# A new order for all five engines in the delta step, with the key staging on ScalarE and the normalisation of x done one step ahead

## What was changed

VectorE's three staging operations of a step become six half-chunk operations on ScalarE (`delta_stage`), the first half staged in the step before. The normalisation of x is cut into centring, rstd and scaling, put one step earlier and spread over the step, with a buffer of its own for the squares. VectorE's ranking treats ties with `is_ge` on parts of one comparison in place of a second comparison and a mask, runs at the end of the step before, and writes the gate in one operation. The split of the expert input reads PSUM. TensorE's expert matmuls, projections and transposes are in a new order. GpSimd does the last output group before the last two expert additions, for which the last mix goes to `y_even`. SyncE's issues are reordered and unrolled. The core of the diff:

```diff
-        squares = sig[:, 2].rearrange("p (j d) -> p j d", j=J)
+        squares = sb("squares", [128, J, D])
...
-        k_now = bank[:, TB, :].rearrange("p (d t) -> p d t", d=HD)
-        nw = bank[:, YB, :].rearrange("p (d t) -> p d t", d=HD)
+        nw, k_now = [[bank[:, at, HD * CH // 2 * part:HD * CH // 2 * (part + 1)].rearrange("p (d t) -> p d t", d=HD)
+                      for at in (TB, YB)] for part in range(2)]
...
+            def moe_finish(n, even=x2):
...
-                tt(x_odd[:], x_odd[:], x2[:], ALU.add).then_inc(odd_added, 1)
+                tt(x_odd[:], x_odd[:], even[:], ALU.add).then_inc(odd_added, 1)
...
             def step1(i, ahead=True, moe=True):
...
-                if not moe:
-                    delta_outputs(i, 0)
-                if ahead:
                     delta_solve(i + 1)
-                if moe:
-                    delta_outputs(i, 0)
-                    moe_add(i - 2, 3)
+                delta_outputs(i, 0)
+                if moe:
+                    moe_add(n, 3)
                 if ahead:
                     delta_queries(i + 1)
+                if moe:
+                    moe_add(n, 5)
                 delta_outputs(i, 1)
-                if moe:
-                    moe_add(i - 2, 5)
-                    moe_finish(i - 2)
                 delta_outputs(i, 2)
+                if moe:
+                    moe_finish(n, y_even)
...
-            def prep_xn(c, first=False):
+            def xn_centre(c):
                 act.wait_ge(x_loaded, 16 * (c + 1))
                 if due(c):
                     act.wait_ge(xn_transposed, c)
...
+            def xn_rstd(c):
+                norm_rstd(xn, square_sum, rstd, c, xn_centred, xn_squared, rstd_log, rstd_ready)
+            def xn_scale(c):
+                norm_scale(xn, rstd, c, rstd_ready, xn_ready)
+            def prep_xn(c):
+                xn_centre(c)
+                xn_rstd(c)
+                xn_scale(c)
...
+            def delta_stage(c, late):
+                if late:
+                    if due(c):
+                        act.wait_ge(step, 4 * NB * c - 1)
+                else:
+                    act.wait_ge(pre, PRE_OPS * (c + 1))
+                    if due(c):
+                        act.wait_ge(step, 4 * (NB * c - NB // 2) - 1)
+                t = slice(HALF * late, HALF * late + HALF)
+                n = slice(NB // 2 * late, NB // 2 * late + NB // 2)
+                nc.scalar.activation(nw[late], wv[:, 0:HD, t], ACT.Copy, scale=-1.0).then_inc(staged, 1)
+                nc.scalar.copy(k_now[late], pin[:, 0, :, t]).then_inc(staged, 1)
+                nc.scalar.copy(prod[:, n, :, HD].rearrange("p n m j -> p m n j"),
+                               wv[:, HD:2 * HD, t].rearrange("p m (n j) -> p m n j", j=BS)).then_inc(staged, 1)
...
                 if moe:
                     moe_expert(n, 0)
-                    if tail:
-                        moe_scale(n - 1, 7, wide=False)
-                    moe_exp(n)
+                if moe and tail:
+                    moe_scale(n - 1, 7, wide=False)
+                delta_stage(i, True)
+                if moe:
                     moe_expert(n, 1)
                 if prep:
-                    prep_xn(c)
+                    prep_xnT(c)
                 if moe:
                     moe_expert(n, 2)
+                delta_turn(i)
+                if far:
+                    xn_centre(c + 1)
+                if moe:
+                    moe_scale(n, 1, wide=False)
                 if prep:
-                    prep_xnT(c)
-                if moe:
-                    moe_scale(n, 1, wide=False)
...
                 if out:
                     out_norm(o)
                 if prep:
-                    prep_sigmoid(c, 0)
+                    prep_sigmoid(c, 1)
+                if out:
...
+                if out:
+                    xf_rstd(o)
+                if moe:
                     moe_scale(n, 3, wide=False)
+                if out:
+                    xf_scale(o)
+                if moe:
...
-                    prep_beta(c)
                 if moe:
                     moe_expert(n, 7)
                 if prep:
+                    prep_beta(c)
+                if far:
+                    xn_rstd(c + 1)
+                if out:
+                    moe_exp(o)
+                if prep:
                     prep_norm(c)
+                if far:
+                    xn_scale(c + 1)
...
-                for e in range(3):
-                    if moe:
-                        moe_expert(n, e, wide=False)
+                if moe:
+                    moe_up(n, 0)
                 if prep:
                     prep_transpose(c)
+                if moe:
+                    moe_down(n, 0, wide=False)
+                    moe_up(n, 1)
+                    moe_up(n, 2)
+                    moe_up(n, 3)
+                    moe_down(n, 1, wide=False)
+                if prep:
+                    prep_project(c, 0)
+                if moe:
+                    moe_down(n, 2, wide=False)
                 if out:
                     out_norms(o)
-                if moe:
-                    moe_expert(n, 3, wide=False)
...
-                    prep_project(c, 0)
-                if moe:
-                    moe_expert(n, 4, wide=False)
+                    prep_project(c, 1)
                 if out:
                     out_project(o)
-                if prep:
-                    prep_project(c, 1)
-                if moe:
-                    moe_expert(n, 5, wide=False)
+                if moe:
+                    moe_down(n, 3, wide=False)
+                    moe_up(n, 4)
                 if prep:
                     prep_project(c, 2)
                 if moe:
+                    moe_up(n, 5)
+                    moe_down(n, 4, wide=False)
                     moe_up(n, 6)
+                    moe_down(n, 5, wide=False)
                 if out:
                     moe_transpose(o)
                 if moe:
-                    moe_down(n, 5, wide=False)
+                    moe_up(n, 7)
+                    moe_down(n, 6, wide=False)
                 if prep:
                     prep_beta(c)
-                if moe:
-                    moe_expert(n, 7, wide=False)
                 if out:
-                    moe_route(o)
+                    moe_route(o, split=True)
                 if prep:
                     prep_norms(c)
                 if moe:
-                    moe_down(n, E - 1, wide=False)
+                    moe_down(n, 7, wide=False)
...
             def delta_take(c, first=False):
-                dve.wait_ge(pre, PRE_OPS * (c + 1))
-                if not first:
-                    dve.wait_ge(step, 4 * NB * c)
-                red(prod[:, :, :, HD].rearrange("p n m j -> p m n j"),
-                    wv[:, HD:2 * HD].rearrange("p m (n j) -> p m n j", j=BS).unsqueeze(4), AX_X, ALU.add).then_inc(taken, 1)
-                ts(nw, wv[:, 0:HD], -1.0, None, ALU.mult).then_inc(taken, 1)
                 if first:
                     nc.vector.memset(hist[:, 0, :, :, BS], 0.0).then_inc(taken, 1)
                 else:
+                    dve.wait_ge(step, 4 * NB * c)
                     dve.wait_ge(o_part, GROUP_OPS * (NG * (c - 1) + 1))
                     red(hist[:, 0, :, :, BS], hist[:, NB, :, :, BS].unsqueeze(3), AX_X, ALU.add).then_inc(taken, 1)
-                nc.vector.tensor_copy(k_now, pin[:, 0]).then_inc(taken, 1)
-                dve.wait_ge(taken, TAKES * (c + 1))
+                dve.wait_ge(taken, c + 1)
...
                         dve.wait_ge(o_part, GROUP_OPS * (NG * (c - 1) + g + 1))
                 if n:
                     dve.wait_ge(step, 4 * (NB * c + n))
-                tt(prod[:, n, :, 0:HD], bc(hist[:, n, :, :, BS], 3, BS), bc(nw[:, :, t], 1, HD),
+                if n in (0, NB // 2):
+                    dve.wait_ge(staged, 6 * c + (5 if n else 2))
+                tt(prod[:, n, :, 0:HD], bc(hist[:, n, :, :, BS], 3, BS), bc(nw[2 * n // NB][:, :, t], 1, HD),
                    ALU.mult).then_inc(step, 1)
...
             def moe_ties(n):
-                dve.wait_ge(route, ROUTE_OPS * n + 4)
-                tt(same, same, bc(lower[:], 1, J), ALU.mult).then_inc(route, 1)
+                dve.wait_ge(route, ROUTE_OPS * n + 3)
+                lp = bank[:, MB, 0:J * E].rearrange("p (j e) -> p j e", j=J)
+                tt(above[:, :, 4:8, 0:4], bc(logit[:, :, 0:4], 2, 4), bc(lp[:, :, 4:8], 3, 4), ALU.is_ge).then_inc(route, 1)
+                for b in (0, 4):
+                    tt(above[:, :, b + 2:b + 4, b:b + 2], bc(logit[:, :, b:b + 2], 2, 2), bc(lp[:, :, b + 2:b + 4], 3, 2),
+                       ALU.is_ge).then_inc(route, 1)
...
+            def moe_weights_now(n):
+                dve.wait_ge(psum_inv, n + 1)
+                if due(EV * n):
+                    dve.wait_ge(odd_scaled, EV * n)
```

(175 more changed lines are left out.)

134 lines of the change are left out of this document (41 added, 93 removed).

## The computation

```python
x = x + delta_rule_attention(layernorm(x))   # 16 heads of 8; the state runs over 512 tokens
x = x + moe(layernorm(x))                    # 8 experts of width 256, the best 2 per token
x = x + linear_attention(x)                  # 16 heads, chunks
x = x + moe(layernorm(x))

def step(S, inp):                            # delta rule, one token
    q_t, k_t, v_t, b_t = inp
    v_new = (v_t - einsum('bhd,bhdm->bhm', k_t, S)) * b_t[..., None]
    S = S + einsum('bhd,bhm->bhdm', k_t, v_new)
    return S, einsum('bhd,bhdm->bhm', q_t, S)

def moe(xt):
    probs = softmax(xt @ Wg); topw, topi = top_k(probs, 2)
    combine = sum(one_hot(topi, 8) * (topw / sum(topw))[..., None], axis=1)
    h = relu(einsum('nd,edf->enf', xt, W1)); y = einsum('enf,efd->end', h, W2)
    return einsum('ne,end->nd', combine, y)
```

## The kernel as it stood

| what | before |
| --- | --- |
| time, median of 3 (lowest, highest) | 980.86 us (978.05, 982.71) |
| profiled execution: time, span | 981.93 us, 980.1 us |
| busy share of the span: PE, DVE, ACT, POOL | 79%, 68%, 54%, 40% |
| chain that ended last: PE, DVE, ACT, issue | 50%, 29%, 8%, 8% |
| second half, 560 to 609 us: PE, DVE busy of 49 us | 47.76 us, 29.64 us |

### Profiler output for the unedited kernel

The page is one execution under the profiler, slowest core; times in us unless marked ns, Lnnn a source line. Parts: engine busy times, 40 slices in busy tenths (PEclk is TensorE's granted clock), DMA queues, the critical chain, the costliest instruction groups (busy, mean ns, idle before and its releaser), DMA issues.

```text
span 980.1 us, 17203 instructions
## 1 busy us (share of the span) xinstructions
PE 770.3 (79%) x5736; PEld 634.5 (65%) x5736; DVE 669.7 (68%) x1476; ACT 524.6 (54%) x1409; POOL 395.6 (40%) x433
## 2 busy tenths in 40 slices
PE   2645156694967859576778899999999999999997
PEld 1424034573756748465666787878787878888786
DVE  1148989888898887989784548484848484747450
ACT  5573446485684846563344836363535353536355
POOL 1075969495876758787343101010101010101012
PEclk9776576797998969997678999999999999999999
DMA  4231121203022030210101000000000000000000
GB/s 147 64 76 47 34 77 35 76 2 100 23 57 63 0 110 0 79 33 11 44 1 44 22 1 23 2 22 0 21 0 12 9 10 11 0 21 1 12 12 12
DMA packets 48589, 32.17 MB, mean 33 GB/s; under 512 B 37664, under 2 KB 38944, under 8 KB 48288
## 3 DMA queue, kind: packets, MB, share of 16 engines
q1 hardware_dynamic: 48544, 31.61, 11.3%
HBM read 18.76 MB, written 12.85 MB: 32 GB/s over the span
## 4 chain that ended last, share of the span: by engine, by line
PE 50%; DVE 29%; ACT 8%; issue 8%; DMA 2%; POOL 1%; SPq 0%; DVEq 0%; ACTq 0%; POOLq 0%
PE bank L1032 16%; PE bank L1171 6%; PE bank L1010 4%; DVE u L1336 4%; PE bank L1012 4%; PE bank L945 4%; PE bank L1011 4%; DVE hist_mem L1603 4%; PE bank L1148 3%; DVE hist_mem L1344 3%; DVE hist_mem L1340 3%; DVE prod_mem L1331 2%; DVE x L1468 2%; PE bank L1183 2%; PE bank L980 1%
## 5 line engine op out<-in xcount | busy, mean ns | idle before, releaser
L1032 PE MATMUL bank<-w,hid 128*128 128x128 f32 x2048 | 268.2, 287 | 62.3 <-DVE x L1468 58.3
L1032 PEld LDWEIGHTS bank<-w,hid 128*128 128x128 f32 x2048 | 259.0, 202 | 77.5 <-issue 33.3
L533 POOL TENSOR_TENSOR x_odd<-x_odd,y_odd 128x512 f32<-128x512 f32 x48 | 63.1, 1315 | 431.3 <-ACT y_odd L732 431.3
L709 ACT ACTIVATE hid<-bank 128x512 f32<-128x512 f32 x256 | 143.8, 600 | 109.8 <-PE bank L1012 106.6
L1010 PE MATMUL bank<-xT_h,w_h 128*128 128x512 f32 x256 | 118.2, 462 | 4.0 <-ACT hid L709 2.6
L1012 PE MATMUL bank<-xT_h,w_l 128*128 128x512 f32 x256 | 103.9, 406 | 0.0
L1011 PE MATMUL bank<-xT_l,w_h 128*128 128x512 f32 x256 | 103.9, 406 | 0.0
L518 POOL TENSOR_TENSOR oq_mem<-hist_mem,q_t 128x384 f32<-128x384 f32 (+1 forms) x96 | 101.9, 1098 | 0.0
L1336 DVE TENSOR_REDUCE u<-prod_mem 128x32 f32<-128x288 f32 x128 | 86.4, 675 | 2.6
L1610 DVE TENSOR_TENSOR prod_mem<-bank,causal 128x1024 f32<-128x1024 f32 x32 | 39.2, 1225 | 54.9 <-PE bank L1148 53.8
L1010 PEld LDWEIGHTS bank<-xT_h,w_h 128*128 128x128 f32 x256 | 50.7, 198 | 32.8 <-issue 15.0
(11 more groups left out here) (164 smaller groups left out, 1453.3 us busy)
## 6 DMA issues: line engine op xcount, KB each, us to landing
s_qkv<-qkv SPq DMA_DIRECT2D x24, 256.0 KB, 3.4
pin<-s_qkv SPq DMA_DIRECT2D x16, 256.0 KB, 2.8
x_in<-in_x SPq DMA_DIRECT2D x8, 256.0 KB, 2.9
q_p<-s_qkv SPq DMA_DIRECT2D x8, 256.0 KB, 2.7
s_o<-o_p SPq DMA_DIRECT2D x8, 256.0 KB, 2.0
o_T<-s_o SPq DMA_DIRECT2D x8, 256.0 KB, 3.0
x_r<-in_x SPq DMA_DIRECT2D x8, 256.0 KB, 3.2
s_x<-x_odd SPq DMA_DIRECT2D x8, 256.0 KB, 2.3
```

What stands on the lines that cost most here:

```text
L709: nc.scalar.activation(hid[:, e % 2, f], bank[:, ZB + f, :], ACT.Relu).then_inc(hid_ready, 1)
L1032: last = nc.tensor.matmul(bank[:, y_bank(e, wide), tokens], hid[:, e % 2, f, tokens], w2[:, e, f], start=(f == 0), stop=(f == FC - 1))
```

## Forecast, written ahead of the run

VectorE's serial recurrence was taken to bound the delta steps, TensorE the second half; 5.9 us over six full steps (about 35 us) plus 2 us in each of the first two gave about 39 us less, 942 us, range 916 to 968.

## Measured

The kernel now needs 4.4% less time.

The changed kernel took 937.75 us (936.11 to 939.41) against 981.26 us for the kernel before (the median of four executions, three of which are in the table above): ratio 0.9557, 95% interval 0.9531 to 0.9582, 43.5 us or 4.4% less. The forecast was 942 us.

What follows compares the result with a forecast made beforehand.

Steps and rivals of the forecast that it cites:

- The sum: Whole kernel: 5.9 us a step over six full steps, plus 2 us in each of the first two, about 39 us.
- Work off VectorE: Delta steps: staging about 2.0 us, split 0.8 and ranking 0.4 leave VectorE's chain, 3.2 us a step.
- everything put into its gaps, work or wait, lengthens the step: Delta steps: VectorE's recurrence is one serial chain, so all 3.2 us of work removed counts in each full step.
- Waits: Delta steps: half of VectorE's 5.4 us waiting for transposed x and an expert's output goes, 2.7 us a step.
- Normalising x a step ahead: Delta steps: takes nearly all of VectorE's 2.91 us wait for x normalised and transposed.
- barely touches: Second half: TensorE sets the pace there and the change hardly affects it; no gain counted.
- The way to the other side: Delta steps: ScalarE waits for GpSimd's solve before staging, TensorE's experts stall 7.9 us a step; 993 us, slower 0.08.
- The forecast's rival: Delta steps: ScalarE's wait for GpSimd's solve costs the 5.9 us saved and 2 us more; 993 us, slower 0.08.

## Review

### Why the prediction was right, and which of its terms were wrong

**What made the gain.** The kernel went from 981.26 to 937.75 us because VectorE, which runs the recurrence in program order, stopped waiting for the other engines in the delta steps: over steps 2 to 6 its waits fell from 28.8 to 4.9 us, 23.9 of the 31.1 us by which these steps got shorter. Two runs separate this from the work that was moved off VectorE. With only the three staging operations put back on VectorE, it was busy 251.98 us in the five steps, nearly as before (253.36), waited 2.0 us, and they took 261.40 us instead of 289.65. With only the staging moved to ScalarE and every order as before, it was busy 246.39 us, nearly as in the changed kernel (245.69), still waited 29.7 us, and they took 284.11 us instead of 258.56. The new order of the engines, with the buffers that allow it, is worth some 26 to 28 us at equal work of VectorE; the work, 3 to 6 us at equal order. TensorE's granted clock rose as well, from 0.88 to 0.93 over these steps, but its busy time did not fall (214.78 and 216.49 us).

**The sum held because errors cancelled.** The forecast had the place of the gain right: VectorE's work and waits in the delta steps. It stood at 39 us less; the medians differ by 43.5, the profiled spans by 42.5. For each of the six steps that run experts (2 to 7) 5.9 us were forecast, 35 in all, and they gave 36.0: 31.1 in steps 2 to 6 and 4.9 in step 7. That these are so close is luck: in steps 2 to 6 the work gave 1.5 us a step in place of 3.2, and the waits 4.8 in place of 2.7. Elsewhere the first two steps gave -0.4 us in place of 4, the transition to the second half 2.9 and the second half 4.0 in place of nothing.

**Work off VectorE: the term was too large.** 3.2 us a step were counted, all on the chain. VectorE's busy time fell by 1.5 us a step (7.7 in five). The staging, counted with 2.0 us in each of eight steps, cost 4.0 us in all when put back. Part of the saving was taken back by three small operations beside GpSimd (the selection of experts went from 470 to 1547 ns), together 10.8 us in five steps, 2.2 a step, for which the forecast had no term. But time given back to VectorE need not shorten a step either: with the selection moved out of GpSimd's way VectorE's work fell by another 6.8 us, its wait for the transposed x rose from 1.1 to 7.1, and the time stayed at 937.97 us. The step that failed is "everything put into its gaps, work or wait, lengthens the step". The likely reason is that other chains are nearly as long as VectorE's. The chain that ended last, followed back through steps 2 to 6 and added up by engine, lay about 123 us on VectorE and 110 on TensorE before, and 141 and 25 after; with the selection moved, it lay about 100 us on VectorE, 44 on TensorE and 39 on ScalarE. How much shorter the other chains are was not measured.

**Waits: the term was too small, and its reason wrong.** 2.7 us a step were counted; the trace shows 4.8 (23.9 in five). Normalising x a step ahead was to end the largest wait, VectorE's for the transposed x. Done alone on the kernel before it gave 997.68 us, in part through a load of x that came too late for it, and left that wait at 14.0 us, with TensorE waiting 44.5 us for VectorE and not for x; undone in the changed kernel it gave 938.36 us. x had been normalised by 291.5 us; its transposes started at 300.22, because TensorE stood 8.46 us in front of a matmul whose bank VectorE's own first mix (adding an expert's output to x) had to free. The wait was a loop from VectorE through TensorE and ScalarE back to VectorE. With the transposes alone moved ahead of that matmul the wait went to nothing and the kernel took 971.76 us. Over steps 2 to 6 TensorE waited 47.8 us for VectorE's mixes in the kernel before and 7.2 in the changed one.

**No single order is the cause.** Of the 13.7 us that this saved, 6.0 came back at VectorE's next wait, for the normalisation of the heads' output; with two VectorE operations a block later as well the kernel took 970.09 us, and the waits stood at the sigmoids of the next chunk. Put back in the changed kernel, the transposes cost 1.9 us, within what the runs can tell. The parts gained together what none of those tried gained alone. Which smallest set of orders reaches 938 us was not found; no run takes the new orders of GpSimd and SyncE, or the added buffers, by themselves.

**Places where nothing or little was forecast.** The first two steps were to gain 2 us each from the staging and gained nothing: up to the start of step 2 VectorE's busy time fell from 105.94 to 101.19 us, and its idle time grew by 5.1. The second half, which the change "barely touches", gained 4.0 us, all from the ranking: alone it gave 973.86 us, and its second half took 415.15 us, as with the whole change; every profiled kernel with the old ranking took 419.08 us or more there, every one with the new ranking 415.24 or less. The 2.9 us of the transition were not foreseen, and no run isolates their cause.

**The way to the other side was real.** The forecast's rival was that ScalarE, waiting for GpSimd's solve before it stages keys, would cost more than the change saves, 993 us. That wait did cost time where the staging alone was moved: 15.6 us at once early in the kernel, and 986.82 us in all. In the changed kernel GpSimd does the solve ahead of its outputs from the first step on, and ScalarE waited for it once, 3.7 us, ahead of step 2 and not in steps 2 to 6.

### What to carry to other kernels

A wait is followed back past the engine that ended it: the operation named (ScalarE's copy) was late because TensorE had stood for VectorE itself, and an earlier input could not help: the wait stayed at 14.0 us. Before a term for work taken off the busiest engine is added up, the wait that its next operations end in has to be looked at, since the saved time can turn into waiting: here 6.8 us less work brought 6.0 us more of one wait. In such a kernel parts tried one by one can each look weak or harmful (here 987 us with the staging alone, 998 with the early normalising, 972 with the early transposes, against 981) and still gain 4.4% together.

### What the runs showed of the hardware

In the changed kernel VectorE operations of 128 x 32 with both inputs in SBUF took up to 2.02 us (the gate) and 1.92 us (the selection of experts) beside GpSimd. The selection ended with GpSimd's operation, as VectorE's and GpSimd's timelines show:

```profile
320.42 1.92 DVE L1491 SCALAR_TENSOR_TENSOR pick<-rank,pexp 128x32 f32<-128x32 f32 x1
```

```profile
320.46 1.82 POOL L530 TENSOR_TENSOR oq_mem<-oq_mem 128x768 f32<-128x768 f32 x1
```

VectorE's ended at 322.34 us, GpSimd's at 322.28. The median of all sixteen selections was 0.18 us. The Trainium skill's page "SBUF — State Buffer", section "Who interferes with whom", states that a VectorE instruction with two SBUF inputs contends with a GpSimd instruction that reads SBUF; the trace agrees (0.18 against 1.92 us). The same section says that a reduction on VectorE never contends on trn2; the recurrence's reductions into `u` agree, with a mean of 0.68 us in steps 2 to 6, where GpSimd was busy 212.86 of 258.56 us, and 0.71 us at the longest of all 128.

In the kernel before, TensorE was slow after it had stood: the 16 matmuls of an expert took 3.42 us after the wait of 8.46 us, at a granted clock of 0.58, near the lower of its two levels (1.2 and 2.4 GHz), and 1.95 us later in the same step without a wait, at 1.00. The granted clock over steps 2 to 6 was 0.88 before and 0.93 after.
